# Attention and routed experts on one core: steps of the routing, TensorE's lead and VectorE's order rearranged

## What was changed

- PE_STEP is 73 in place of 72: TensorE issues each unit one step later among the other steps, one unit ahead of VectorE and ScalarE in place of two, and keeps four banks one step longer.
- The routing of the first group moves one step later, the turned rows of batch 3 too. Batch 5's y moves from step 67 to 65, its routing from 69 to 67, its stage of the lists from 73 to 71. Batch 6's y moves from 75 to 74, its logits from 77 to 76, its lists from 81 to 80.
- VectorE's division of batch 7 moves from step 75 to 74, ahead of unit 0 in its order.
- The sums of a tile (the output bank plus the bias) come first in VectorE's last unit of the next tile, and the multiplication by the gates stays last. The copies of bias, slots and gates (rows_known) are a function of their own, and for tile 0 they come a step sooner.

```diff
-    PE_STEP = 72
+    PE_STEP = 73
...
-        3: dict(div=44, divide=45, ao=46, aT=47, o=48, add=49, store=50, ln2=49, norm2=50, y=51, yT=52),
+        3: dict(div=44, divide=45, ao=46, aT=47, o=48, add=49, store=50, ln2=49, norm2=50, y=52, yT=53),
...
-        5: dict(div=59, divide=59, ao=60, aT=61, o=61, add=62, store=63, ln2=62, norm2=64, y=67, yT=68),
-        6: dict(div=67, divide=67, ao=68, aT=69, o=70, add=71, store=72, ln2=72, norm2=73, y=75, yT=76),
-        7: dict(div=75, divide=75, ao=76, aT=77, o=78, add=78, store=79, ln2=78, norm2=79, y=81, yT=82)}
+        5: dict(div=59, divide=59, ao=60, aT=61, o=61, add=62, store=63, ln2=62, norm2=63, y=65, yT=66),
+        6: dict(div=67, divide=67, ao=68, aT=69, o=69, add=70, store=72, ln2=71, norm2=72, y=74, yT=75),
+        7: dict(div=75, divide=74, ao=76, aT=77, o=78, add=78, store=79, ln2=78, norm2=79, y=81, yT=82)}
     ROUTES = {
-        0: dict(logits=44, choose=45, gate_exp=46, count=46, gates=47, tags=47, places=47, rows=48, scatter=48),
+        0: dict(logits=45, choose=46, gate_exp=47, count=47, gates=48, tags=48, places=48, rows=49),
...
-        3: dict(logits=69, choose=70, gate_exp=70, count=71, gates=71, tags=71, places=72, rows=72, scatter=73),
-        4: dict(logits=77, choose=77, gate_exp=78, count=79, gates=79, tags=79, places=80, rows=80, scatter=81),
+        3: dict(logits=67, choose=67, gate_exp=68, count=69, gates=69, tags=69, places=70, rows=70),
+        4: dict(logits=76, choose=76, gate_exp=77, count=78, gates=78, tags=78, places=79, rows=79),
...
-    LISTED = {0: (2, 62), 1: (3, 73), 2: (4, 81), 3: (5, 87)}
-    SCATTERS = {steps["scatter"] + j: (i, j) for i, steps in ROUTES.items() for j in range(TOP * TT * len(GROUPS[i]))}
+    LISTED = {0: (2, 62), 1: (3, 71), 2: (4, 80), 3: (5, 87)}
+    SCATTERS = [(49 + j, 0, j) for j in range(8)] + [(56 + j, 1, j) for j in range(8)]
+    SCATTERS += [(first + j, i, j) for i, first in ((2, 64), (3, 71), (4, 80), (5, 87)) for j in range(4)]
...
         def dve_unit(u):
             i, pair = divmod(u, 4)
+            if pair == 3 and i:
+                summed(i - 1)
             if HT[i] > 1:
                 hidden_low(i, pair)
             elif pair >= 2:
@@
             if pair >= 2:
                 w2_low(i, pair - 2)
             if pair == 1 and i + 1 < NTILE:
+                rows_known(i + 1)
                 rows_low(i + 1)
             if pair == 3 and i:
-                scaled_sum(i - 1)
+                scaled(i - 1)
...
+                if s == PE_STEP - 1:
+                    rows_known(0)
                 if s == PE_STEP:
                     rows_low(0)
```

More of the change, by code:

```diff
@@ L128, in build @@
-        1: dict(logits=53, choose=53, gate_exp=54, count=54, gates=55, tags=55, places=55, rows=56, scatter=56),
-        2: dict(logits=59, choose=59, gate_exp=60, count=60, gates=61, tags=61, places=61, rows=62, scatter=64),
-        3: dict(logits=69, choose=70, gate_exp=70, count=71, gates=71, tags=71, places=72, rows=72, scatter=73),
-        4: dict(logits=77, choose=77, gate_exp=78, count=79, gates=79, tags=79, places=80, rows=80, scatter=81),
-        5: dict(logits=83, choose=83, gate_exp=84, count=85, gates=85, tags=85, places=86, rows=86, scatter=87)}
@@ L133, in build @@
-    LISTED = {0: (2, 62), 1: (3, 73), 2: (4, 81), 3: (5, 87)}
-    SCATTERS = {steps["scatter"] + j: (i, j) for i, steps in ROUTES.items() for j in range(TOP * TT * len(GROUPS[i]))}
+        0: dict(logits=45, choose=46, gate_exp=47, count=47, gates=48, tags=48, places=48, rows=49),
+        1: dict(logits=53, choose=53, gate_exp=54, count=54, gates=55, tags=55, places=55, rows=56),
+        2: dict(logits=59, choose=59, gate_exp=60, count=60, gates=61, tags=61, places=61, rows=62),
+        3: dict(logits=67, choose=67, gate_exp=68, count=69, gates=69, tags=69, places=70, rows=70),
@@ L135, in build @@
+        4: dict(logits=76, choose=76, gate_exp=77, count=78, gates=78, tags=78, places=79, rows=79),
+        5: dict(logits=83, choose=83, gate_exp=84, count=85, gates=85, tags=85, places=86, rows=86)}
+    LISTED = {0: (2, 62), 1: (3, 71), 2: (4, 80), 3: (5, 87)}
+    SCATTERS = [(49 + j, 0, j) for j in range(8)] + [(56 + j, 1, j) for j in range(8)]
+    SCATTERS += [(first + j, i, j) for i, first in ((2, 64), (3, 71), (4, 80), (5, 87)) for j in range(4)]
     START, LAST = -16, 100
@@ L666, in pool_attention @@
                         normalise(1, now["norm2"])
-                if s in SCATTERS:
-                    scatter(s, *SCATTERS[s])
+                for step, i, j in SCATTERS:
+                    if step == s:
+                        scatter(s, i, j)
                 if s in POOL_TILES:
@@ L807, in w2_low, with rows_known @@
                                           ALU.subtract))
-        def rows_low(i):
-            k, c, n = i % 2, column[i], HT[i] * P
+        def rows_known(i):
+            k, c = i % 2, column[i]
             dve.wait_ge(table_done.sem, stage_of(i))
@@ L821, in rows_low @@
                                              .rearrange("p t o -> p (t o)")))
+        def rows_low(i):
+            k, n = i % 2, HT[i] * P
             dve.wait_ge(xg_hi.sem, i + 1)
@@ L840, in hidden_low, with summed @@
                                          hp[i % 2][0][:, c, 0:n].bitcast(F32), ALU.subtract))
-        def scaled_sum(i):
+        def summed(i):
             k = i % 2
@@ L850, in scaled_sum, with scaled @@
             for t in range(HT[i]):
-                now = y_sum.after(dve.tensor_tensor(y[k][:, t], y_bank[:, t], b2_in[i % 3][:], ALU.add))
+                y_sum.after(dve.tensor_tensor(y[k][:, t], y_bank[:, t], b2_in[i % 3][:], ALU.add))
+        def scaled(i):
+            k = i % 2
             dve.wait_ge(scale_done.sem, i + 1)
             for t in range(HT[i]):
-                dve.wait_ge(y_sum.sem, now - HT[i] + 1 + t)
+                dve.wait_ge(y_sum.sem, halves_to(i) + 1 + t)
                 y_out.after(dve.tensor_scalar(y[k][:, t], y[k][:, t], scale[i % 4][:, t:t + 1], None, ALU.mult))
@@ L876, in dve_experts @@
                 dve_unit(u)
-            scaled_sum(NTILE - 1)
+            summed(NTILE - 1)
+            scaled(NTILE - 1)
         def dve_attention():
```

## What the kernel has to compute

```python
def _L0_xattn_ref(Q, K, V, Wq, Wk, Wv, Wo, bo, ...):      # 8 batches, 256 tokens, 16 heads of 16
    ...
    attn = jnp.einsum('nhqd,nhkd->nhqk', q, k) / jnp.sqrt(jnp.asarray(D, q.dtype))
    ...
    p = jax.nn.softmax(attn, axis=-1)
    out = jnp.einsum('nhqk,nhkd->nhqd', p, v)
    out = out.transpose(0, 2, 1, 3).reshape(n, lq, e)
    return jnp.einsum('nle,fe->nlf', out, Wo) + bo

def _L0_ffn_ref(x, w_gate, W1, b1, W2, b2):               # 2048 tokens, 8 experts, top 2, hidden 1024
    gate = jax.nn.softmax(flat_x @ w_gate.T, axis=-1)
    topk_scores, topk_idx = jax.lax.top_k(gate, TOP_K)
    cw = (jax.nn.one_hot(topk_idx, N_EXPERTS, dtype=flat_x.dtype) * topk_scores[..., None]).sum(axis=1)
    h = jax.nn.gelu(jnp.einsum('td,edh->teh', flat_x, W1) + b1, approximate=False)
    y = jnp.einsum('teh,ehd->ted', h, W2) + b2
    out = jnp.einsum('ted,te->td', y, cw)
    return out.reshape(B, S, D)

x = x + _L0_xattn_ref(_layernorm(x, axis=-1), ctx_1024, ctx_1024, ...)
x = x + _L0_ffn_ref(_layernorm(x, axis=-1), ...)
```

## The kernel as it stood

| | |
|---|---|
| time, median of 3 runs | 516.05 us (509.96 to 518.75) |
| the profiled execution | 511.65 us |
| its span | 510.2 us |
| TensorE matmul (PE) busy | 445.4 us, 87% |
| VectorE (DVE) busy | 363.8 us, 71% |
| ScalarE (ACT) busy | 327.3 us, 64% |
| GpSimd (POOL) busy | 174.9 us, 34% |
| mean granted TensorE clock | 0.957 of full speed |
| chain that ended last | PE 50%, DVE 12%, DMA 11%, issue 9%, ACT 8% |

### One profiled run, no edit

One profiled execution on the slowest core, in us unless ns is written; L12 is line 12 of the kernel. 1 busy time (PEld: TensorE's weight loads), 2 busy tenths in 40 slices (PEclk: granted clock), 3 DMA queues, 4 the chain that ended last, 5 costly groups with the idle time before them and its releaser, 6 DMA issues.

```text
span 510.2 us, 10200 instructions
## 1 busy us (share of the span) xinstructions
PE 445.4 (87%) x3586; PEld 374.4 (73%) x3586; DVE 363.8 (71%) x803; ACT 327.3 (64%) x523; POOL 174.9 (34%) x220
## 2 busy tenths in 40 slices
PE   5697999999896876968989797999999999999892
PEld 3364666676664653658979797999889888898872
DVE  4457777777665767457889984988777879779650
ACT  2133776677355455749879674988686967968640
POOL 5144341372418346030544422242221422222213
PEclk9799999999899998897999899999999999999977
DMA  7675624415023122690668699697877696887602
GB/s 232 180 223 165 218 88 151 137 67 168 31 89 135 46 76 75 210 365 3 219 181 253 179 276 328 213 274 243 229 239 280 211 297 213 250 307 204 210 12 33
DMA packets 44624, 93.19 MB, mean 183 GB/s; under 512 B 6990, under 2 KB 30350, under 8 KB 38684
## 3 DMA queue, kind: packets, MB, share of 16 engines
q1 hardware_dynamic: 35340, 81.56, 48.3%
q0 software_dynamic: 7152, 9.46, 9.3%
q10 hardware_dynamic: 2080, 1.49, 1.0%
HBM read 63.10 MB, written 14.32 MB: 152 GB/s over the span
## 4 chain that ended last, share of the span: by engine, by line
PE 50%; DVE 12%; DMA 11%; issue 9%; ACT 8%; POOL 5%; SPq 4%; ACTq 0%; another core or an unknown queue 0%; DVEq 0%; POOLq 0%
PE bank L1387 11%; PE S L1351 9%; DMA w_in<-in_W 7%; PE bank L1454 5%; PE S L1486 4%; DVE nmax L947 4%; PE bank L1521 3%; PE bank L1429 3%; PE bank L1446 2%; ACT hf L1163 2%; PE S L1364 2%; PE S L1509 2%; PE bank L1437 2%; POOL x2n L612 2%; ACT Q L1125 2%
## 5 line engine op out<-in xcount | busy, mean ns | idle before, releaser
L581 POOL DMA_INDIRECT out<-y,slot x39 | 69.9, 1793 | 175.8 <-DVE y L855 100.8
L947 DVE TENSOR_REDUCE nmax<-S 128x4 f32<-128x1024 f32 x64 | 78.3, 1224 | 49.7 <-PE S L1486 43.4
L1351 PE MATMUL S<-xgT,Q 128*128 128x256 f32 x512 | 97.7, 290 | 1.6 <-DVE xgT L823 1.4
L1259 ACT ACTIVATE prob<-S 128x1024 f32<-128x1024 f32 x64 | 65.7, 1026 | 34.2 <-PE S L1509 26.8
L1351 PEld LDWEIGHTS S<-xgT,Q 128*128 128x128 f32 x512 | 80.2, 193 | 2.7 <-issue 2.7
L1387 PE MATMUL bank<-W2p,hp 128*128 128x256 f32 x528 | 69.9, 290 | 5.4 <-DVE y L851 5.4
L1163 ACT ACTIVATE hf<-S,b1c 128x256 f32<-128x256 f32 x128 | 53.2, 467 | 30.8 <-PE S L1351 27.3
L800 DVE TENSOR_TENSOR K<-w_in,Q 128x1024 fp32r<-128x1024 f32 x46 | 55.9, 1222 | 23.9 <-ACT Q L1125 20.6
L1351 PE MATMUL S<-xgT,K 128*128 128x256 f32 x256 | 72.9, 285 | 0.0
L1387 PEld LDWEIGHTS bank<-W2p,hp 128*128 128x128 f32 x528 | 66.5, 196 | 5.8 <-issue 5.8
L839 DVE TENSOR_TENSOR hp<-hf,hp 128x512 fp32r<-128x512 f32 x64 | 44.0, 688 | 19.5 <-ACT hp L1183 19.5
(11 more groups left out here) (205 smaller groups left out, 817.3 us busy)
## 6 DMA issues: line engine op xcount, KB each, us to landing
w_in<-in_W SPq DMA_DIRECT2D x46, 1024.0 KB
K<-flat_k SPq DMA_DIRECT2D x24, 256.0 KB, 2.4
Q<-flat_q SPq DMA_DIRECT2D x24, 256.0 KB
xg<-lists SPq DMA_DIRECT2D x16, 265.0 KB
b_in<-in_b SPq DMA_DIRECT2D x23, 128.0 KB
lists<-zero SPq DMA_DIRECT2D x9, 265.0 KB
cin<-in_ctxT SPq DMA_DIRECT2D x8, 256.0 KB, 3.6
xin<-in_x SPq DMA_DIRECT2D x8, 256.0 KB, 4.1
```

The source lines that it names most:

```text
L581: st_y[i % 4].after(pool.indirect_dma_start(out=out, out_offset=bass.IndirectOffsetOnAxis(ap=slot[i % 4][:, t:t + 1], axis=0), in_=y[i % 2 ...
L947: max_done.after(dve.tensor_reduce(nmax[n % 4][:, :, :, m].rearrange("p t r -> p r t"), S1[:].rearrange("p r (t k) -> p r t k", t=TT), AX. ...
L1259: exp_done.after(act.activation(prob[s % 4][:].rearrange("p r t l -> p (r t l)"), S2[:].rearrange("p r l -> p (r l)"), ACT.Exp, scale=SCALE))
L1351: ins = pe.matmul(h_bank[pair][:, u, 0:n], W1p[k][a][:, kc, m * P:(m + 1) * P], xgT[k][c][:, kc, 0:n], start=(j == 0), stop=(j == len(term ...
```

## Measured

Change in run time: +0.63%.

| | before | after |
|---|---|---|
| median of 36 runs | 510.85 us (504.38 to 522.45) | 511.87 us (508.55 to 529.68) |
| ratio to before, runs compared as said below | | 1.0063, 95% interval 1.0039 to 1.0087 |
| the profiled execution's span | 510.2 us | 509.5 us |
| TensorE matmul busy | 445.4 us | 448.5 us |
| VectorE busy | 363.8 us | 362.4 us |

The kernel became slower by 0.6%, about 3 us, and less than its own runs spread. The ratio compares the runs within 1.5% of each kernel's fastest, which leaves out 15 of the 36 of before (all of them at 515 to 522 us) and 3 of the 36 of after, whereas over all runs the medians differ by 0.2% and the means (512.6 and 512.8 us) by less than 0.1%. The median of before that the prediction started from, 516.05 us, was that of three runs.

What follows compares the result with a forecast made beforehand. TensorE was taken as busiest, VectorE close behind. Gains of 4 + 1.5 + 0.7 us made 6.2 us, of which 5 us were kept because VectorE is crowded: 516 us to 511.0 us, range 504.0 to 518.0 us.

Steps and rivals of the forecast that it cites:

- The division's gap goes: TensorE's 4.85 us idling after batch 7's sums' transposes, until VectorE's division: 4 us of it expected to go.
- the clock's loss: After TensorE's division gap the clock was down about 7 us, loss estimated at 2.5 us; perhaps 1.5 us expected back.
- the 5.5 us of gain: On TensorE around batch 7's division: 4 us of the gap plus 1.5 us of the clock's loss expected to go.
- The sum first saves 0.7 us: VectorE's chain ahead of tile 7: sum first removes 0.68 us; low half of W2 still gates the loads.
- The first group's shift counts as nothing: First group's routing one step later, during attention: counted as nothing, since routing doesn't set attention's pace there.
- The smaller lead lets TensorE run dry: Units a step later; tile 7's zeros and rows no sooner or some 4 us later: about 520 us; no separate chance.

## Afterwards

### Why the prediction was wrong, with what the runs showed

**The outcome and its main cause.** The forecast was 511 us out of 516, thus 1% faster; measured was 0.6% slower (ratio 1.0063, 1.0039 to 1.0087; the medians of all 36 runs, 510.85 and 511.87 us, differ by 0.2%). That the time lies within 1 us of the forecast is luck: the forecast took 5 us off the 516.05 us of three runs, and from the 510.85 us of 36 runs the same sum would have given 506 us. The main cause is that the constant that sets TensorE's lead also sets the steps at which W1's halves and tile 0's rows are prepared, on every engine. Tile 0 is ready about 5 us later, and the first hidden unit starts 27.4 us after VectorE's last maximum of the attention scores in place of 22.5 us. With the units one step later and the preparation left at its old steps, and nothing else of the change, the kernel took 0.986 of the time before (0.9812 to 0.9907), whereas with the preparation moved along, as in the change, it took 1.0012 (0.9972 to 1.0052). That is 1.5% for the preparation by itself, and it eats the whole gain of the later units. Inside the full change, putting the preparation back brought 1.0063 down to 1.0005 (0.9964 to 1.0046).

That is less than 1.5%, and a second part of the change accounts for some of it: batch 6's statistics and normalisation and the list operations now stand ahead of tile 0's rows in VectorE's order. With the preparation put back in the full change TensorE still waited 3.68 us for the rows, and the first unit started at 24.6 us. With both the preparation and the units put back and this order kept it started at 27.3 us, but the clock there was 0.51 between 200 and 210 us (1.00 with the preparation alone put back, 0.66 before the change), so how much of the delay is the order's and how much the clock's is open.

**The division's gap goes: right, but no gain was seen from it.** The prediction expected 4 us of the 4.85 us wait of TensorE for batch 7's division, and 1.5 us of the clock's loss behind it. That wait did vanish. (The clock was low for about 6 us behind it, from 231.98 to 237.9 us, where the prediction read 7.) But a wait of 5.12 us for tile 0's rows, 1.42 us before the change, opened a few microseconds ahead of it, and the clock fell there instead: 0.56 in the 220 to 230 us stretch, where it had been 1.00, and 0.79 in the next, where it had been 0.66. The step that failed is the one that took the gap's end for the only thing in the way and did not follow what else was counted from the same constant: the 5.5 us of gain were booked, and the delay of tile 0's preparation got no term. The earlier division was never run by itself. Added together with the new routing steps to a kernel with the later units and the sums first it changed nothing (1.0068 without, 1.0063 with both), and the fastest kernel, 0.986, still waited 3.50 us at that place.

**The sum first saves 0.7 us: the wrong sign.** Two loads of SyncE on the way to the zeros are released by VectorE: that of weights by the low half of W2, and behind it that of the bias by the sum. In the kernel before, the low half of W2 ended at 287.55 us, the load of weights was issued at 287.58, and that of the bias at 288.37, 0.79 us later. With the sum first the second follows the first after 0.52 us (290.28 and 290.80 us), so the chain saves only 0.27 us behind W2's low half, while the sum's 0.7 us now stand ahead of it. From the start of VectorE's work in this unit to the load of the bias are 2.64 us before (from 285.73 us) and 3.04 us after (from 287.76 us): 0.4 us are lost there. A second place was not foreseen, the end. There the multiplication that releases GpSimd's store now stands behind a low half of hidden rows and one of W2, 3.54 us from sum to store in place of 1.81. In the time the effect is small or unsettled: putting the sums last again on top of the early preparation brought 1.0005 to 0.9976, with intervals that overlap, with the late preparation it brought nothing (1.0065 against 1.0063), and adding the sums first to the later units alone brought 1.0012 to 1.0068, with intervals that overlap too.

**The first group's shift counts as nothing: right in the sum, not in the way.** Counted from VectorE's first maximum of the attention scores (one for each step, 0 to 63), VectorE reached step 53 after 141.1 us in place of 147.9, so 6.8 us ahead, and step 63, the last, after 178.4 in place of 177.9: all of it was given back. The granted clock moved along. The busy time by stretch (the columns are the stretch, its length, the busy us of PE, PEld, DVE, ACT and POOL with their counts, the granted clock, the DMA share and GB/s), first of the kernel before, then after:

```profile
130.00:140.00 10.00, 8.00 (x70) 6.69 (x70) 5.98 (x17) 3.41 (x5) 4.54 (x5) 0.78 0.01 3
140.00:150.00 10.00, 8.93 (x91) 6.08 (x91) 6.90 (x17) 5.90 (x11) 0.00 (x0) 0.88 0.33 111
...
180.00:190.00 10.00, 7.37 (x83) 5.03 (x83) 6.59 (x17) 5.77 (x9) 4.87 (x6) 1.00 0.20 70
```

```profile
130.00:140.00 10.00, 9.66 (x99) 7.46 (x97) 6.67 (x16) 5.08 (x8) 4.54 (x5) 1.00 0.17 61
140.00:150.00 10.00, 7.50 (x78) 5.36 (x71) 7.94 (x27) 5.18 (x10) 0.61 (x1) 1.00 0.19 59
...
180.00:190.00 10.00, 7.08 (x58) 5.65 (x60) 5.38 (x16) 3.47 (x5) 3.14 (x4) 0.73 0.16 56
```

The dip of the clock moved from 130 to 150 us to 170 to 190 us. The changed kernel needs 37.3 us from step 53 to 63, the kernel before 30.0, and the four other kernels with the new routing steps 35.8 to 36.4 us. The time goes with the clock also where the routing is the old one: of the kernels with the old routing steps three had a clock of 1.00 between 180 and 190 us and needed 30.0 us, one had 0.83 and needed 34.3, and one had 0.62 and needed 37.4. Whether the low clock lengthens the steps or the waits among them lower the clock wasn't separated.

**The routing's new steps, with the earlier division, cost 1.2%.** The prediction gave them no price. With the early preparation and the sums last, the kernel with the new routing steps, the earlier division and the earlier copies took 0.9976 (0.9943 to 1.0009), and without them 0.986. The normalisation ahead of tile 0's rows seems to be a small part of it: TensorE waits 3.7 us for the rows with these steps, and none without, but the first unit starts only 0.8 us later (24.6 against 23.8 us), and tile 7's transposes 4.0 us later (117.2 against 113.2 us). Most of the cost thus arises behind the first unit. How it is shared among batch 5's earlier routing, batch 6's, the division and the copies was not tried, and so its cause stays open. With the late preparation the same parts cost nothing (1.0068 without them, 1.0063 with them).

**The smaller lead lets TensorE run dry: the opposite.** The prediction's strongest way to the slower side blamed the units' later steps, which leave TensorE a lead of one unit over VectorE in place of two. With the lead put back to two units and the rest of the change kept, the kernel took 1.0147 (1.0074 to 1.0221, from four runs), and TensorE waited 5.5 us for VectorE ahead of the output matmuls, a wait that is absent from the changed kernel. The units' later steps are the only gain of the change that the runs show, 1.4% with the preparation left at its old steps.

### What to carry to other kernels

A constant that counts the steps of one kind of work may count others too: before it is moved, list what hangs on it, and move only what the argument was about; here the same constant held 1.4% of gain and a loss as large. On an engine whose program order is its schedule, look at what a moved operation now stands in front of, and not only at what it waits for. And when a change has several parts, they can hide each other: the preparation moved along was worth 1.5% in one kernel and 0.6% in another, and the new routing steps with the division 1.2% in one and nothing in another. So add each part to the kernel before as well as taking it out of the kernel after.

### What the runs showed of the hardware that was not expected

The granted clock in one stretch went with the order of the work, and in another it did not. The five profiled kernels without the new routing steps had a clock of 0.72 to 0.81 between 130 and 140 us, where TensorE had waited 2.00 us for the division in the kernel before; of the five with them four had 1.00 there and one 0.83. Between 180 and 190 us it was the other way: 0.56 to 0.73 in all five with the new steps, 1.00 in three of the five without, and 0.83 and 0.62 in the other two. These five issue the same work in the same order up to there, so one order gave clocks from 0.62 to 1.00, and the ten steps around it took from 30.0 to 37.4 us. A single profile can therefore differ from another by 7 us ahead of the place where a change acts.
